# Layer-0 self-attention in units of eight heads, with the first mixture layer's steps of batch 0 laid between them

## The diff under test

Each batch is cut into two units of eight heads, `h = 2 * batch + half`; a unit's scores take two banks, 0 and 1 or 2 and 3, so that the scores of unit h wait for the exponentials of unit h - 2 alone. The projections move to banks 4 to 7, and the scores of the first unit are issued after four of the eight pairs. Value projections stand between the units instead of ahead of them, the transposes use banks 4 and 5, the weighed heads and the output projection bank 6. The steps of the mixture layer for batch 0 are spread over the later units: expert matmuls start after the scores of the last unit and stand between the transposes and the weighing of the last units. The constants for the next layer are built on VectorE near the end of the stage and no longer ahead of the first maximum. Of the eight idle-filling matmuls (`keep_warm`) behind the experts four stay. The load of the squared keys waits for all eight units' scores.

The diff, cut to the new order of each engine and the new functions; removed lines are left out, as they stand in the kernel above. The order is ScalarE's, then VectorE's, then TensorE's.

```diff
...
+            def queries0_out(i):
                 act.wait_ge(q0_mm, i + 1)
...
+                nc.scalar.copy(q0_t[:, i, :], ps[:, 4 + i % 2, :]).then_inc(q0_ready, 1)
+            def exps_heads(h, quarters=(0, 1)):
+                b, k = h // 2, h % 2
+                act.wait_ge(s1_max, 2 * h + 2)
+                if h >= 4:
+                    act.wait_ge(p1_trans, 2 * (h - 3))
+                for s in [8 * k + 4 * quarter + j for quarter in quarters for j in range(4)]:
+                    ex = nc.scalar.activation(probs1[b % 2][:, s, :], ps[:, s // 4, (s % 4) * S:(s % 4 + 1) * S],
+                                              ACT.Exp, bias=nmax1[:, b, s:s + 1], scale=SCALE0,
+                                              accum_out=sum1[:, b, s:s + 1])
+                if 1 in quarters:
+                    ex.then_inc(s1_exp, 1)
+            def probs1_out(h):
+                for i in range(2):
+                    j = 2 * (h % 2) + i
+                    act.wait_ge(p1_trans, 2 * h + i + 1)
+                    nc.scalar.copy(probs1_t[h // 2 % 2][:, j * BANK:(j + 1) * BANK], ps[:, 4 + i, :])\
                       .then_inc(p1_ready, 1)
...
+            for i in range(5):
+                queries0_out(i)
             act.wait_ge(k_stored, 16 * B * len(PAIRS_QK))
...
+            exps_heads(0, (0,))
+            queries0_out(5)
+            exps_heads(0, (1,))
+            queries0_out(6)
+            queries0_out(7)
+            for h in range(2 * B):
+                if h + 1 < 2 * B:
+                    exps_heads(h + 1)
+                if h == 5:
                     gate_exps(0)
...
+                probs1_out(h)
...
+            def max_heads(h):
+                b, half = h // 2, slice(8 * (h % 2), 8 * (h % 2) + 8)
+                dve.wait_ge(s1_mm, h + 1)
+                nc.vector.tensor_reduce(max1[:, b, half], ps[:, 2 * (h % 2):2 * (h % 2) + 2, :].rearrange("p k (h c) -> p (k h) c", c=S),
                                         AX.X, ALU.max).then_inc(s1_max, 1)
...
+                dve.wait_ge(s1_max, 2 * h + 1)
+                nc.vector.tensor_scalar_mul(nmax1[:, b, half], max1[:, b, half], -SCALE0).then_inc(s1_max, 1)
+            def normalise(h):
+                b, half = h // 2, slice(8 * (h % 2), 8 * (h % 2) + 8)
+                dve.wait_ge(s1_exp, h + 1)
+                nc.vector.reciprocal(rsum1[:, b, half], sum1[:, b, half]).then_inc(s1_norm, 1)
+                dve.wait_ge(s1_norm, 2 * h + 1)
+                nc.vector.tensor_tensor(probs1[b % 2][:, half, :], probs1[b % 2][:, half, :],
+                                        rsum1[:, b, half].unsqueeze(2).to_broadcast([P, HEADS // 2, S]), ALU.mult)\
                   .then_inc(s1_norm, 1)
...
+            def heads_out(h):
+                dve.wait_ge(h1_mm, h + 1)
+                nc.vector.tensor_copy(heads_t[:, 4 * (h % 2):4 * (h % 2) + 4, :],
+                                      ps[:, 6, :].rearrange("p (i c) -> p i c", c=S)).then_inc(h1_ready, 1)
+            def values0_out(m):
+                bank = 6 + m % 2 if m < 4 else 7
+                dve.wait_ge(v0_mm, m + 1)
+                nc.vector.tensor_copy(v0[:, m // 2, BANK * (m % 2):BANK * (m % 2 + 1)], ps[:, bank, :]).then_inc(v0_ready, 1)
             def add_heads(b):
                 dve.wait_ge(y1_mm, b + 1)
...
+            for i in range(4):
+                keys0_out(i)
+            max_heads(0)
+            for i in range(4, PAIRS):
+                keys0_out(i)
+            normalise(0)
+            max_heads(1)
+            values0_out(0)
+            values0_out(1)
+            max_heads(2)
+            normalise(1)
+            values0_out(2)
+            values0_out(3)
+            max_heads(3)
+            heads_out(0)
+            values0_out(4)
+            normalise(2)
+            values0_out(5)
+            max_heads(4)
+            heads_out(1)
+            values0_out(6)
+            normalise(3)
+            values0_out(7)
+            add_heads(0)
+            row_norm_stats(dve, 0, 0)
+            max_heads(5)
+            row_norm_vector(dve, 0, 0)
+            heads_out(2)
+            normalise(4)
+            row_norm_out(dve, 0, 0, SIDE_BANK)
+            max_heads(6)
+            scores_of_gates(0)
+            heads_out(3)
+            normalise(5)
+            relus(0, 0)
+            add_heads(1)
+            max_heads(7)
+            heads_out(4)
+            relus(0, 1)
+            normalise(6)
+            scale_gates(0)
+            relus(0, 2)
+            heads_out(5)
+            relus(0, 3)
+            normalise(7)
+            gates_out(0)
+            add_heads(2)
+            add_experts(0, 0)
+            heads_out(6)
+            constants()
+            add_experts(0, 1)
+            heads_out(7)
+            add_experts(0, 2)
             add_heads(B - 1)
...
             row_norm_stats(dve, 0, 1)
...
+            def project0(i):
                 if i >= 2:
                     pe.wait_ge(q0_ready, i - 1)
...
+                nc.tensor.matmul(ps[:, 4 + i % 2, :], w_qkv[:, 0, 2 * DH * i:2 * DH * (i + 1)], xn_t[:],
                                  start=True, stop=True).then_inc(q0_mm, 1)
                 if i >= 2:
                     pe.wait_ge(k0_ready, i - 1)
...
+                nc.tensor.matmul(ps[:, 6 + i % 2, :], w_qkv[:, 1, 2 * DH * i:2 * DH * (i + 1)], xn_t[:],
                                  start=True, stop=True).then_inc(k0_mm, 1)
...
+            def scores_heads(h):
+                b, k = h // 2, h % 2
+                if b == 0:
+                    pe.wait_ge(q0_ready, 4 * (k + 1))
+                    pe.wait_ge(k0_ready, 4 * (k + 1))
+                else:
+                    pe.wait_ge(s1_exp, h - 1)
+                for i in range(4 * k, 4 * k + 4):
                     for odd in range(2):
                         rows = slice(DH * odd, DH * (odd + 1))
...
+                        mm = nc.tensor.matmul(ps[:, 2 * k + odd, (i % 4) * S:(i % 4 + 1) * S],
                                               q0_t[rows, i, b * S:(b + 1) * S], k0_t[rows, i, b * S:(b + 1) * S],
                                               start=True, stop=True)
                 mm.then_inc(s1_mm, 1)
...
+            def transpose_heads(h):
+                b, k = h // 2, h % 2
+                pe.wait_ge(s1_norm, 2 * h + 2)
+                for i in range(2):
+                    if h >= 1:
+                        pe.wait_ge(p1_ready, 2 * (h - 1) + i + 1)
+                    for c in range(4):
+                        tr = nc.tensor.transpose(ps[:, 4 + i, c * S:(c + 1) * S],
+                                                 probs1[b % 2][:, 8 * k + 4 * i + c, :], ident[:])
+                    tr.then_inc(p1_trans, 1)
+            def weigh_heads(h):
+                b, k = h // 2, h % 2
+                pe.wait_ge(p1_ready, 2 * h + 2)
+                pe.wait_ge(v0_ready, min(2 * B, max(4, h + 1)))
+                if h >= 1:
+                    pe.wait_ge(h1_ready, h)
+                if h >= 2 and h % 2 == 0:
+                    pe.wait_ge(x_done, B + h // 2)
+                for i in range(4 * k, 4 * k + 4):
+                    for odd in range(2):
+                        at = (8 * k + 4 * odd + i % 4) * S
+                        head = 2 * i + odd
+                        mm = nc.tensor.matmul(ps[DH * odd:DH * (odd + 1), 6, (i % 4) * S:(i % 4 + 1) * S],
+                                              v0[:, b, head * DH:(head + 1) * DH], probs1_t[b % 2][:, at:at + S],
+                                              start=True, stop=True)
+                mm.then_inc(h1_mm, 1)
+            def values0(m):
+                bank = 6 + m % 2 if m < 4 else 7
+                if m >= 2:
+                    pe.wait_ge(v0_ready, m - 1 if m < 4 else m)
+                nc.tensor.matmul(ps[:, bank, :], xn_t[:, m // 2 * S:(m // 2 + 1) * S],
+                                 w_qkv[:, 2, BANK * (m % 2):BANK * (m % 2 + 1)], start=True, stop=True).then_inc(v0_mm, 1)
...
+            for i in range(4):
+                project0(i)
+            scores_heads(0)
+            for i in range(4, PAIRS):
+                project0(i)
+            scores_heads(1)
+            values0(0)
+            transpose_heads(0)
+            values0(1)
+            scores_heads(2)
+            values0(2)
+            values0(3)
+            scores_heads(3)
+            weigh_heads(0)
+            values0(4)
+            transpose_heads(1)
+            values0(5)
+            scores_heads(4)
+            weigh_heads(1)
+            values0(6)
+            transpose_heads(2)
+            values0(7)
+            project_heads(0)
+            scores_heads(5)
+            weigh_heads(2)
+            transpose_heads(3)
+            pe.wait_ge(v0_ready, 2 * B)
+            norm_row(0, 0)
+            scores_heads(6)
+            gate_logits(0)
+            weigh_heads(3)
+            transpose_heads(4)
+            hidden(0, 0)
```

(111 more changed lines are left out.)

## The computation

```python
def _L0_attn_ref(x, kernel, WO):
    ...
    q = jnp.einsum('bsm,hmd->bhsd', x, kernel[0])
    k = jnp.einsum('bsm,hmd->bhsd', x, kernel[1])
    v = jnp.einsum('bsm,hmd->bhsd', x, kernel[2])
    scale = jnp.float32(1.0 / (d * d * h))
    scores = jnp.einsum('bhsd,bhtd->bhst', q, k) * scale
    attn = jax.nn.softmax(scores, axis=-1)
    out = jnp.einsum('bhst,bhtd->bhsd', attn, v)
    out = jnp.transpose(out, (0, 2, 3, 1)).reshape(b, s, d * h)
    out = jnp.einsum('bsf,fm->bsm', out, WO[0])
    return out

def _L0_ffn_ref(x, gate_w, gate_b, w1, b1, w2, b2):
    ...
    logits = xf @ gate_w + gate_b
    probs = jax.nn.softmax(logits, axis=-1)
    gates, expert_idx = jax.lax.top_k(probs, K)
    h = jax.nn.relu(jnp.einsum('nc,ech->neh', xf, w1) + b1)
    expert_out = jnp.einsum('neh,ehc->nec', h, w2) + b2
    onehot = jax.nn.one_hot(expert_idx, E, dtype=xf.dtype)
    weights = jnp.einsum('nk,nke->ne', gates, onehot)
    out = jnp.einsum('ne,nec->nc', weights, expert_out)
    return out.reshape(b, t, c)

# the whole: six residual blocks, the second and third of them are the ones above
x = x + _L0_xattn_ref(_layernorm(x, axis=-1), ctx_1024, ctx_1024, ...)
x = x + _L0_attn_ref(_layernorm(x, axis=-1), L0_attn_kernel, L0_attn_WO)
x = x + _L0_ffn_ref(_layernorm(x, axis=-1), L0_ffn_gate_w, L0_ffn_gate_b, L0_ffn_w1, L0_ffn_b1, L0_ffn_w2, L0_ffn_b2)
x = x + _L1_xattn_ref(ctx_1024, _layernorm(x, axis=-1), ...)
x = x + _L1_attn_ref(_layernorm(x, axis=-1), ...)
x = x + _L1_ffn_ref(_layernorm(x, axis=-1), ...)
return x
```

## Where the time went without the edit

| | before |
|---|---|
| median of 3 runs | 564.13 us (563.11 to 565.72) |
| profiled execution: time / span | 568.12 us / 566.3 us |
| mean granted clock of TensorE | 0.951 of full speed |
| busy share of the span: TensorE / ScalarE / VectorE / GpSimd | 86% / 61% / 36% / 9% |
| chain that ended last, by engine | TensorE 56%, VectorE 17%, ScalarE 13%, issue 6%, DMA 4% |

### Its profile

The page is one execution under the profiler, slowest core; times in us unless marked ns, Lnnn a source line. Parts: engine busy times, 40 slices in busy tenths (PEclk is TensorE's granted clock), DMA queues, the critical chain, the costliest instruction groups (busy, mean ns, idle before and its releaser), DMA issues.

```text
span 566.3 us, 9115 instructions
## 1 busy us (share of the span) xinstructions
PE 487.4 (86%) x3713; PEld 248.4 (44%) x3713; DVE 202.5 (36%) x552; ACT 347.1 (61%) x546; POOL 53.2 (9%) x76
## 2 busy tenths in 40 slices
PE   5988987897766679999799998999989997668697
PEld 2566665543655643443144432444232222345336
DVE  4235325248554352214022240313314101644852
ACT  1356455225663019989799799988999994213420
POOL 4044244103000000000000000000000000000000
PEclk8699999999997879999799999999999999779989
DMA  7774494796000008050700407022199000000000
GB/s 233 185 187 136 163 350 170 260 237 135 2 1 0 2 2 176 1 113 16 153 2 10 104 16 154 1 65 48 34 213 141 2 1 5 1 1 1 0 1 19
DMA packets 35783, 47.26 MB, mean 83 GB/s; under 512 B 12188, under 2 KB 26264, under 8 KB 35096
## 3 DMA queue, kind: packets, MB, share of 16 engines
q1 hardware_dynamic: 35736, 46.62, 32.2%
HBM read 32.19 MB, written 14.42 MB: 82 GB/s over the span
## 4 chain that ended last, share of the span: by engine, by line
PE 56%; DVE 17%; ACT 13%; issue 6%; DMA 4%; SPq 1%; POOL 1%; POOLq 0%; DVEq 0%; ACTq 0%
PE ps L1667 14%; PE ps L1649 7%; ACT k_parts L774 6%; PE ps L1504 4%; PE ps L1479 4%; PE ps L1368 3%; PE ps L1385 3%; PE ps L1793 3%; DMA wide<-q_rep 2%; PE ps L1821 2%; ACT work L700 2%; DVE k_parts L928 2%; DVE x_res L994 2%; DVE max L858 2%; PE ps L1686 1%
## 5 line engine op out<-in xcount | busy, mean ns | idle before, releaser
L774 ACT ACTIVATE k_parts<-ps 128x1024 f32<-128x1024 f32 x256 | 240.4, 1090 | 22.6 <-PE ps L1649 22.5
L1667 PE MATMUL ps<-k_parts,v 128*32 128x512 f32 x1024 | 138.1, 612 | 4.3 <-DVE weights L1076 3.3
L1649 PE MATMUL ps<-wide,work 48*128 48x256 bf16 x1024 | 85.2, 274 | 9.9 <-DMA wide<-q_rep 5.1
L1649 PEld LDWEIGHTS ps<-wide,work 48*128 48x128 bf16 x1024 | 36.3, 94 | 82.8 <-ACT k_parts L774 62.2
L1667 PEld LDWEIGHTS ps<-k_parts,v 128*32 128x32 f32 x1024 | 20.2, 108 | 32.9 <-issue 24.4
L498 PE MATMUL ps<-ident_h 128*128 128x512 bf16 x114 | 29.4, 412 | 4.0 <-POOL ident_h L640 2.6
L976 DVE TENSOR_SCALAR wide<-ps,b_cols 128x128 f32<-128x128 f32 x64 | 18.0, 345 | 37.6 <-PE ps L1479 37.6
L1076 DVE COPY weights<-ps 128x512 f32<-128x512 f32 x8 | 5.5, 690 | 65.9 <-PE ps L1667 65.9
L469 POOL TENSOR_TENSOR rstd<-var_eps,minus_half 128x1 f32<-128x1 f32 x8 | 4.3, 543 | 253.2 <-DVE var_eps L459 253.2
L1479 PEld LDWEIGHTS ps<-xn_t,k_parts 128*128 128x128 f32 x128 | 17.2, 199 | 24.0 <-issue 13.6
L754 ACT ACTIVATE k_parts<-ps,nmax 128x128 f32<-128x128 f32 x64 | 22.4, 407 | 5.8 <-DVE nmax L922 5.8
(11 more groups left out here) (247 smaller groups left out, 630.0 us busy)
## 6 DMA issues: line engine op xcount, KB each, us to landing
key_rep<-k_parts SPq DMA_DIRECT2D x24, 512.0 KB, 6.3
work<-key_rep SPq DMA_DIRECT2D x64, 192.0 KB, 5.5
work<-in_mask_BxS_ik SPq DMA_DIRECT2D x4, 1024.0 KB, 6.0
wide<-key_rep SPq DMA_DIRECT2D x1, 2048.0 KB, 12.8
q_rep<-weights SPq DMA_DIRECT2D x24, 64.0 KB, 2.0
wide<-q_rep SPq DMA_DIRECT2D x6, 192.0 KB, 3.8
k_parts<-in_L_ffn_w SPq DMA_DIRECT2D x1, 1024.0 KB, 5.6
k_parts<-in_L_ffn_W_gate_up SPq DMA_DIRECT2D x2, 512.0 KB, 7.3
```

Of the source, the lines that this page charges most:

```text
L774: nc.scalar.activation(probs_d[:, at:at + 2 * BANK], ps[:, bank:bank + 2, :].rearrange("p k c -> p (k c)"), ACT.Exp, scale=SCALE1).then_in ...
L1649: mm = nc.tensor.matmul(ps[:, 2 * (u % NBUF) + half, i * QW:(i + 1) * QW], key_ring[rows, g, c * P:(c + 1) * P], q_rows[b % 2][rows, g * Q ...
L1667: mm = nc.tensor.matmul(ps[32 * i:32 * (i + 1), SUM_BANK, :].rearrange("p (h c) -> p h c", h=2), v1[:, at_v:at_v + 32], probs[:, :, i % 2, :],
```

## Measured

Change in run time: -3.4%.

| | before | after |
|---|---|---|
| median | 564.92 us (563.11 to 568.45) | 546.0 us (544.61 to 547.48) |
| ratio | | 0.9658, 95% interval 0.9599 to 0.9717 |
| profiled execution: time / span | 568.12 / 566.3 us | 547.48 / 545.3 us |
| first projection to the end of the stage | 109.5 to 202.4 us: 92.9 us | 109.5 to 180.2 us: 70.7 us |
| first exponential of the loop behind | 211.2 us | 188.6 us |

A forecast was written before the change was run, and what follows sets the result against it. No engine was taken to bound the stage; one batch's chain, with engines taking turns, sets its length. Eight blocks from about 133 us end near 181 us, some 20 us sooner, kept by the loop: 544 us, range 535 to 554.

The forecast's parts named there:

- full overlap fails in places: Attention stage: VectorE serves maximum, scaling and sums in program order, so a unit takes about 5 us, 6 to 7 with experts.
- the stage ends near 181 us: End of the stage: from about 133 us eight blocks end near 181 us, some 20 us sooner.
- eight chains in turn (575 us): Slower case, chance 0.03: ordered waits let no units overlap; chains of about 12 us from 117 us end near 213 us.
- ScalarE's earlier start: First exponential, at 129.04 us after waiting 5.8 us for the maximum, can follow the first four key pairs, about 120 us.
- the stage's own work is 55 us: TensorE from 124.4 us to the last expert: 44.5 us plus about 11 of 15.5 us, against 78 elapsed.
- The 2 us that the prediction added for VectorE's smaller operations: VectorE in the stage: eight half-size units add eight small operations of each kind, some 2 us.
- the loop behind keeps the gain whole: Loop after the stage: unchanged, so it keeps the whole gain of some 20 us.

## Looking back

### Why the prediction was right, and where a step was not

**The main cause.** The stage from the first projection to the last expert or output projection fell from 92.9 to 70.7 us, mainly because TensorE stopped taking turns with VectorE and ScalarE: its idle time went from 24.0 to 6.8 us for the same matmuls. Two parts of the change carry this, and a run with the last hidden quarter and the experts put back behind the attention divides them. The units of eight heads shortened the attention with what was left in it from 80.1 to 66.4 us, 13.7 us. The expert steps between the units were worth 6.1 us in the stage (76.8 against 70.7 us). The remaining 2.4 us are the tail of experts itself, which in that run took 10.4 us at full clock against 12.8 us before. Counted on to the loop's first exponential, the expert steps are worth 8.5 of 22.6 us, since with the experts at the end the clock fell to 0.69 behind them and the way to the loop took 10.8 us instead of 8.4. The 13.7 us hold all that is new in the attention's order; what the value projections between the units are worth by themselves was not measured. The constants on VectorE had ended at 125.4 us in the old kernel, and the first maximum waited for the scores until 126.45 us, so that moving them gained nothing there.

**That full overlap fails in places, and the stage ends near 181 us.** It ended at 180.2 us. Eight blocks of TensorE's program were forecast, from one unit's scores to the next unit's and behind the last scores from one weighing to the next, at 5 us without and 6 to 7 us with expert steps. They took between 3.8 and 8.2 us: the first two, with no expert step in them, 6.3 and 6.9 us, the last two, with five of the eight experts, 3.8 and 4.4 us. The sizes erred both ways, so it is partly luck that their sum, 46.7 us from the fourth unit's scores at 133.5 us, came out near the forecast (48 us from 133 us). The forecast of the time took 20 us off, where its own end of 181 us gives 21.4.

**That two units overlap, against eight chains in turn (575 us).** They do, and the stage did not come near eight chains. With the scores held until the exponentials of the unit just before had ended, as one pair of banks would force it, the kernel took 557.9 us and its stage 82.6 us: TensorE waited 11.2 us for exponentials, for which it does not wait after the change. So scores two units deep are worth 11.9 us of the stage, and even without them it stayed under the old 92.9 us.

**That ScalarE's earlier start helps.** It did start at 120.25 us instead of 129.04 us, as forecast, but this is no gain by itself. With the first scores behind all projections the stage took 75.1 us, since TensorE stood 4.0 us at the first unit's transposes, whose scaling was not done. With a value projection and the third unit's scores moved ahead of those transposes as well it took 71.1 us, though the first exponential was still 5.9 us later than after the change. The prediction gave the head start as something that the change lets happen and put no price on it. What cost time here was unready work in front of ready work in TensorE's program.

**That the stage's own work is 55 us at the clock of the old rows.** This step left out a term. The rows of the old kernel had matmuls at half the clock, and the same matmuls took 5.0 us less after the change, 63.9 against 68.9 us over the whole stage. The prediction named the granted clocks of 0.80 and 0.77 and took the busy times as they stood. With matmuls that fill waits the old order ran the stage at a clock of 0.98 and gained 3.0 us, 562.08 us in all. So the clock is a part of the result, and under a quarter of it. The 2 us that the prediction added for VectorE's smaller operations did come (busy for 47.1 us in the stage before, 49.2 us after). In the old kernel the clock was granted at 0.50 from 178 to 182 us (1.2 of 2.4 GHz), behind four microseconds in which TensorE was busy for 1.1:

```profile
174.00:176.00 2.00, 0.54 (x5) 0.34 (x4) 1.39 (x3) 0.00 (x0) 0.00 (x0) 1.00 0.00 0
176.00:178.00 2.00, 0.59 (x3) 0.60 (x4) 2.00 (x4) 0.00 (x0) 0.00 (x0) 0.67 0.00 0
178.00:180.00 2.00, 2.00 (x10) 1.68 (x9) 0.86 (x5) 0.59 (x1) 0.00 (x0) 0.50 0.00 0
180.00:182.00 2.00, 2.00 (x11) 1.82 (x10) 0.00 (x0) 0.59 (x1) 0.00 (x0) 0.50 0.00 0
```

With the first scores behind all projections it was granted at 0.65 for 7.3 us right behind the wait of 4.0 us. The Trainium skill, "TensorE: Matmul & The Clock Gate", Part 1, describes the gate as following how busy TensorE has been of late, with these two levels; the traces agree, as the new order brings the mean clock of the stage from 0.92 to 1.00 with no matmuls added.

**That the loop behind keeps the gain whole.** The loop's first exponential came 22.6 us earlier, the span ended 21.0 us earlier, and the medians differ by 18.9 us. Part of this is which executions were profiled: before it was one 3.2 us above the median, after one 1.5 us above it. From that exponential to the end the profiled executions took 355.1 us before and 356.7 us after. Behind the first 300 us of it the granted clock was lower after the change (first row after, second row before):

```profile
488.60:545.30 56.70, 49.63 (x202) 27.67 (x202) 25.89 (x82) 13.72 (x22) 2.05 (x2) 0.89 0.02 5
```

```profile
511.20:566.30 55.10, 46.61 (x204) 25.91 (x203) 26.51 (x84) 14.56 (x23) 2.04 (x2) 0.96 0.02 5
```

But this code is the same in all the kernels, and in the traces of five others, in which only the stage differs, it took 350.8 to 354.3 us. So it varies by some microseconds without a change to it. The 356.7 us are the longest of the seven, 2.4 us above the longest of those five, and with one trace of each kernel it stays open whether the change itself gives a part of its gain back here. This is why the kernels are told apart by the stage and not by the medians alone.

### What to carry to other kernels

Where engines take turns over one buffer set, halve the unit and give each half its own banks, so that the next unit's scores run under this unit's exponentials; then lay independent work into the gaps that are left: the expert steps cost 4.3 us there and 10.4 us at the end. Write the order of the bottleneck engine so that nothing unready stands in front of work that could go: putting the third unit's scores and a value projection ahead of transposes that were not ready was worth 4.0 us, and with that order a head start of 5.9 us for the first exponential only 0.4 us. Take busy times for an estimate from rows at the clock that the changed kernel will have, and compare variants by the stage that changed when the unchanged rest varies by as much as the effect.

### What was not expected of the hardware

With the first scores behind all projections, one wait of 4.0 us on TensorE cost about half as much again: the granted clock was 0.65 in the 7.3 us behind it, and TensorE's busy time of the stage rose by 2.2 us. Likewise, with the experts put back behind the attention, their ten microseconds at little more than half density (5.6 of 10.4 us busy) ran at full clock themselves, and the stretch behind them, in which TensorE was busier (8.0 of 10.8 us), at 0.69. The price of a thin stretch can so fall on the work behind it.
